# Interleaving matmuls across PSUM banks in a split-precision encoder on eight cores

## Chip, cores and metric

One Trainium2 chip; the same program runs on its 8 cores, each on 128 of the 1024 samples. The metric is the device time in microseconds of the slowest core.

## The reference, cut to what matters

Two encoders, real and imaginary (`er`, `ei`), each 2048 → 2048 → 2048, feed a complex attention over N = 4 positions of width D = 512, an output projection, a pairwise interference stage and a small dense tail:

```python
def enc(W1, b1, g, be, W2, b2):
    h = jax.nn.gelu(_ln(x @ W1.T + b1, g, be), approximate=False)
    return (h @ W2.T + b2).reshape(Bsz, N, D)
sr = enc(er_W1, ...); si = enc(ei_W1, ...)
...
out_r = jnp.einsum('bhnm,bhmd->bhnd', w, vr)...
attn_r = out_r @ Wo_r.T + bo_r
attn_i = out_i @ Wo_i.T + bo_i
R = jnp.einsum('bnd,ned->bne', attn_r, int_Wr) - jnp.einsum('bnd,ned->bne', attn_i, int_Wi)
I = jnp.einsum('bnd,ned->bne', attn_r, int_Wi) + jnp.einsum('bnd,ned->bne', attn_i, int_Wr)
...
h = jnp.maximum(h @ W_top1 + b_top1, 0.0)
h = jnp.maximum(h @ W_top2 + b_top2, 0.0)
y = h @ W_top3
```

## The kernel before

Every engine's program is written out by hand as one block, with semaphores; nothing is scheduled by a tool, so the order of the code is the order of each queue.

**Weights.** All weights arrive as units of 1 MB (128 partitions × 2048 float32), loaded by SyncE (L330) into a ring of six slots, `raw`. A slot is free again once the unit has been split (`released`, on `w_lo_ready`). Splitting makes two reduced-precision words of each weight: ScalarE casts half a unit to `w_hi` (`split_hi`, L398), VectorE subtracts to get `w_lo` (`split_lo`, L678). The words stand in a ring of seven halves (`WORDS`); ScalarE may overwrite a half once the matmuls that read it have signalled `w_used`.

**Encoder layers.** `layer_unit(layer, e, k)` multiplies contraction tile k of the input by its weight unit. The unit's 2048 output columns are four chunks of 512, each with its own PSUM bank (`bank(4 * e + c)`); `low_banks` in the profile are banks 0 to 3, `high_banks` 4 to 7. Every product is three matmuls (`THREE = ((0, 0), (0, 1), (1, 0))`: high × high, high × low, low × high), so there are 12 matmuls of 128×512 per unit and 768 in the 64 units of two layers and two encoders. A half of a unit (two chunks, six matmuls) starts after one wait on `w_lo_ready`, and its last matmul signals `w_used`. The chunk loop is outside the loop over `THREE`: three matmuls go to one bank, then three to the next. `layer_bias` closes each bank with two matmuls and signals `g_done`.

**Projections.** `values` (L1037) and `query_key` (L1050) put 12 matmuls in a row into one bank. They are not touched.

**Output projection.** `project_out(part, kts, mts)` computes the attention output's transposed projection. For contraction tile kt, each output tile mt in `mts` gets its three matmuls into its own bank (banks 4 to 7 for part 0; banks 0, 3, 1, 2 for part 1). At kt = 3 the third matmul of each mt signals `o_done`, and ScalarE evicts that bank with the bias (`a_out`, L513) into `a_re` (part 0) or `a_im` (part 1). TensorE's order at the end of this stage is

```python
project_out(0, (3,))
turn_o(7)
interfere(0, (2,))
project_out(1, (3,), (0, 1, 2))
project_out(1, (0, 1, 2, 3), (3,))
interfere(1, (2,))
for s in range(2 * N):
    interfere(s, (0, 1) if s < 2 else (2, 0, 1))
```

`interfere(0, (2,))` (L1140) waits for all four `a_re` (`a_ready` ≥ 4). ScalarE's queue holds `a_out(0, 0..3)`, then `o_out(7)` (L508), then `a_out(1, 0..3)`. VectorE finishes `o_low(7)` (L797), which `project_out(1, (3,), ...)` needs, and then does two additions per mt in `sum_parts` (L804: `a_sum`, L806: the difference in place), both waited for in full by the products 0 and 1 of `interfere(0, ...)` (`as_ready` ≥ 8).

Of the kernel before, what the change touches and what calls it, by code (L numbers as in the profile page):

```python
# [28 lines left out]
P = 128  # L29
# [10 lines left out]
DT = D // P  # L40
# [53 lines left out]
THREE = ((0, 0), (0, 1), (1, 0))  # L94
# [20 lines left out]
def build_program(nc):  # L115
# [28 lines left out]
    with ExitStack() as ctx:  # L144
# [3 lines left out]
        def sem(name):  # L148
            return ctx.enter_context(nc.semaphore(name))
# [91 lines left out]
        def bank(i):  # L241
            return (low_banks if i < 4 else high_banks)[:, (i % 4) * D:(i % 4 + 1) * D]
# [17 lines left out]
        S = {name: sem("s_" + name) for name in names}  # L260
# [7 lines left out]
        def words(h):  # L268
            return w_hi[:, h % WORDS, :], w_lo[:, h % WORDS, :]
# [10 lines left out]
        def h_of(e, word):  # L280
            return hs[:, 2 * e + word, :].rearrange("p (k b) -> p k b", k=KT)
# [702 lines left out]
        def _(pe):  # L984
# [5 lines left out]
            def layer_unit(layer, e, k):  # L990

                u = ENC[layer][e] + k
                x = (x_hi, x_lo) if layer == 0 else (h_of(e, 0), h_of(e, 1))
                for half in range(2):
                    h = 2 * u + half
                    w = words(h)
                    pe.wait_ge(S["w_lo_ready"], h + 1)
                    for chunk in range(2):
                        c = 2 * half + chunk
                        for j, (a_, b_) in enumerate(THREE):  # L1000
                            mm = pe.matmul(bank(4 * e + c), x[a_][:, k, :], w[b_][:, chunk * 512:(chunk + 1) * 512],  # L1001
                                           start=k + j == 0, stop=False)
                    mm.then_inc(S["w_used"], 1)
# [97 lines left out]
            def project_out(part, kts, mts=range(DT)):  # L1101
                for kt in kts:
                    h = 2 * (WO + part) + kt // 2
                    w = words(h)
                    pe.wait_ge(S["w_lo_ready"], h + 1)
                    pe.wait_ge(S["o_rest"], TURNS.index(2 * kt + part) + 1)
                    if part:

                        pe.wait_ge(S["o_rest"], 8 if 3 in mts else 6)
                        pe.wait_ge(S["x1_copied"], 1)  # L1110
                    else:
                        pe.wait_ge(S["score_free"], 4 * DT)
                    for mt in mts:
                        at = slice(kt % 2 * 512 + mt * P, kt % 2 * 512 + (mt + 1) * P)
                        for j, (a_, b_) in enumerate(THREE):
                            mm = pe.matmul(bank(O_I_BANK[mt] if part else 4 + mt), w[a_][:, at], o_t[:, b_, part, kt, :],  # L1116
                                           start=kt + j == 0, stop=kt == DT - 1 and j == 2)
                        if kt == DT - 1:
                            mm.then_inc(S["o_done"], 1)

            def interfere(s, products=(2, 0, 1)):
                half, n = divmod(s, N)
# [79 lines left out]
            for e in range(2):  # L1202
                for k in range(KT):
                    if e == 0 and k % 4 == 0:
                        pe.wait_ge(S["x_lo_ready"], k // 4 + 1)
                    layer_unit(0, e, k)
                    if ZT_AFTER[0] <= ENC[0][e] + k < ZT_AFTER[0] + 4:
                        turn_z(0, ENC[0][e] + k - ZT_AFTER[0])
                layer_bias(0, e)
            for k in range(KT):  # L1210
                if k % 4 == 0:
                    pe.wait_ge(S["h_lo_ready"], k // 4 + 1)
                layer_unit(1, 0, k)
                if ZT_AFTER[1] <= G2_R + k < ZT_AFTER[1] + 4:
                    turn_z(1, G2_R + k - ZT_AFTER[1])
            layer_bias(1, 0)
            for k in range(KT):
                if k % 4 == 0:
                    pe.wait_ge(S["h_lo_ready"], 4 + k // 4 + 1)
                layer_unit(1, 1, k)  # L1220
                if S_T_AFTER <= G2_I + k < S_T_AFTER + N:
                    turn_s(0, G2_I + k - S_T_AFTER)
# [25 lines left out]
            top_x(2)  # L1248
            turn_o(3)
            project_out(0, (0, 1))  # L1250
            turn_o(4)
            top_x(3, (0, 1))
            turn_o(5)
            top_x(3, (2, 3))
            project_out(0, (2,))
            project_out(1, (0, 1, 2), (0, 1))
            turn_o(6)
            project_out(1, (0, 1, 2), (2,))
# [42 lines left out]
            for kt in range(DT):  # L1301
                pe.wait_ge(S["z2_t_ready"], kt + 1)
                for mt in range(DT):
                    mm = pe.matmul(bank(4)[:, mt * P:(mt + 1) * P], w[:, kt, mt * P:(mt + 1) * P],
                                   tb[:, kt * P:(kt + 1) * P], start=False, stop=kt + mt == 2 * DT - 2)
# [4 lines left out]
            for kt in range(DT):  # L1310
                pe.wait_ge(S["h1_t_ready"], kt + 1)
                mm = pe.matmul(bank(5)[:, 0:TOP2], tc[:, kt * P:(kt + 1) * P], w[:, kt, :], start=kt == 0, stop=kt == DT - 1)
# [72 lines left out]
```

## Time and profile before

| what | value |
|---|---|
| runs of the kernel, us | 474.83, 495.6, 476.28 |
| median of them | 476.28 us |
| profiled execution, span of its slowest core (4) | 470.1 us |
| spans of the other cores | 462.7 to 469.8 us |
| own time of the profiled execution | not listed; the two shorter runs are 4.7 and 6.2 us above its span |
| PE, busy | 416.0 us (88%), 1874 matmuls |
| PEld, weight loads | 330.8 us (70%), 1874 |
| DVE / ACT busy | 339.4 us / 274.9 us |
| DMA | 95.85 MB, mean 204 GB/s |

A time of a run includes what lies before the first and behind the last instruction, so it stands above the span. PE's busy time overstates the work: a matmul's row is drawn from its start to its modelled end, and neighbours overlap. The distance from one start to the next is what a matmul takes in a stream. DVE is VectorE, ACT is ScalarE, POOL is GpSimd, SP is SyncE.

### The profile page before, as it was taken

To read this page: it belongs to the slowest core of one execution; us is meant where nothing else is said; L and a number is where in the kernel's file an instruction comes from. 1 tells how busy PE (TensorE), PEld (TensorE's weight loads), DVE (VectorE), ACT (ScalarE), POOL (GpSimd) and SP (SyncE) were. 2 spreads that over 40 slices of the span, in tenths; PEclk is the share of its full clock that TensorE was granted. 3 is DMA by queue.
4 is the path that set the end of the run, shared out by engine and by line. 5 is a ranking of instruction groups with operands and counts; after the bars stand their busy time and mean duration, and the time that the engine had idled before them with its cause. 6 is when DMAs were issued, how large, how long until landed. Compare 5 with 4: busy or idle time off the path is not lost.

```text
span 470.1 us, 5039 instructions; the slowest of 8 cores (462.7 to 470.1 us)
## 1 busy us (share of the span) xinstructions
PE 416.0 (88%) x1874; PEld 330.8 (70%) x1874; DVE 339.4 (72%) x495; ACT 274.9 (58%) x399; POOL 43.6 (9%) x37
## 2 busy tenths in 40 slices
PE   2489999989999999999999999997969982989992
PEld 1266667777788778888788888765757872878971
DVE  2276987958995897976625695999785589988510
ACT  3265866999889988765775787650815222221320
POOL 2300000000000000000000000010022374422000
PEclk9689999999999998999999999998979996999998
DMA  7999999999999999999943033000381442210000
GB/s 185 284 346 308 340 342 340 343 331 326 333 339 338 343 343 346 337 330 333 346 158 113 15 109 144 0 2 0 107 336 49 178 180 91 89 46 0 1 1 0
DMA packets 14224, 95.85 MB, mean 204 GB/s; under 512 B 1876, under 2 KB 1892, under 8 KB 2932
## 3 DMA queue, kind: packets, MB, share of 16 engines
q1 hardware_dynamic: 13832, 94.94, 59.7%
q0 software_dynamic: 368, 0.59, 0.5%
q8 instruction: 15, 0.25, 0.2%
q14 instruction: 9, 0.07, 0.1%
HBM read 95.52 MB, written 0.00 MB: 203 GB/s over the span
## 4 chain that ended last, share of the span: by engine, by line
PE 36%; DMA 27%; DVE 21%; ACT 8%; issue 6%; SPq 0%; DVEq 0%; ACTq 0%
DMA raw<-w1r 11%; PE low_banks L1001 8%; DMA raw<-w1i 6%; PE low_banks L1050 6%; DMA raw<-w2i 6%; PE high_banks L1001 4%; DVE w_lo L678 4%; PE low_banks L1037 3%; DMA raw<-w_split 3%; ACT w_hi L398 2%; DVE att_tmp L786 2%; PE high_banks L1116 2%; PE low_banks L1116 2%; DVE w_att L772 2%; PE high_banks L1062 2%
## 5 line engine op out<-in xcount | busy, mean ns | idle before, releaser
L678 DVE TENSOR_TENSOR w_lo<-raw,w_hi 128x1024 fp32r<-128x1024 f32 x144 | 169.4, 1220 | 57.5 <-ACT w_hi L398 57.3
L398 ACT CAST w_hi<-raw 128x1024 fp32r<-128x1024 f32 x144 | 143.3, 1047 | 43.0 <-DMA raw<-w1r 16.0
L1001 PE MATMUL low_banks<-w_hi,x_hi 128*128 128x512 f32 x64 | 28.2, 441 | 21.2 <-DVE w_lo L678 21.2
L1001 PE MATMUL high_banks<-w_hi,hs 128*128 128x512 f32 x128 | 42.0, 404 | 0.0
L1001 PE MATMUL low_banks<-w_hi,hs 128*128 128x512 f32 x128 | 41.8, 399 | 0.0
L1050 PE MATMUL low_banks<-hs,w_hi 128*128 128x512 f32 x128 | 39.8, 392 | 0.0
L1001 PEld LDWEIGHTS low_banks<-w_hi,x_hi 128*128 128x128 f32 x64 | 13.0, 203 | 28.7 <-DVE w_lo L678 13.9
L377 POOL TENSOR_TENSOR sup<-raw 128x1024 f32<-128x1024 f32 x1 | 2.9, 2880 | 286.2 <-PE low_banks L1050 286.2
L1001 PEld LDWEIGHTS low_banks<-w_hi,hs 128*128 128x128 f32 x128 | 24.0, 188 | 7.0 <-DVE w_lo L678 1.3
L1001 PEld LDWEIGHTS high_banks<-w_hi,hs 128*128 128x128 f32 x128 | 24.7, 193 | 5.6 <-issue 0.4
L1001 PE MATMUL high_banks<-w_hi,x_hi 128*128 128x512 f32 x64 | 26.4, 413 | 2.2 <-DVE w_lo L678 2.2
L1050 PEld LDWEIGHTS low_banks<-hs,w_hi 128*128 128x128 f32 x128 | 24.0, 188 | 5.0
L1001 PE MATMUL low_banks<-w_lo,x_hi 128*128 128x512 f32 x64 | 26.5, 414 | 0.0
L1001 PE MATMUL low_banks<-w_hi,x_lo 128*128 128x512 f32 x64 | 26.4, 413 | 0.0
L534 ACT ACTIVATE n_then_cos<-ri 128x256 f32<-128x256 f32 x8 | 3.3, 416 | 38.1 <-DVE ri L816 38.1
L1001 PE MATMUL high_banks<-w_lo,hs 128*128 128x512 f32 x64 | 25.5, 399 | 0.0
L1001 PE MATMUL high_banks<-w_lo,x_hi 128*128 128x512 f32 x64 | 25.0, 391 | 0.0
L1001 PE MATMUL high_banks<-w_hi,x_lo 128*128 128x512 f32 x64 | 25.0, 391 | 0.0
L1001 PE MATMUL low_banks<-w_lo,hs 128*128 128x512 f32 x64 | 25.0, 391 | 0.0
L1050 PE MATMUL low_banks<-hs,w_lo 128*128 128x512 f32 x64 | 24.9, 389 | 0.0
L475 ACT ACTIVATE k_st<-low_banks,cols_sb 64x512 f32<-64x512 f32 x24 | 16.4, 685 | 8.2 <-PE low_banks L1050 8.0
L1037 PE MATMUL low_banks<-w_hi,hs 128*128 128x512 f32 x64 | 20.8, 396 | 0.0
(190 smaller groups left out, 794.8 us busy)
## 6 DMA issues: line engine op xcount, KB each, us to landing
raw<-w1i SPq DMA_DIRECT2D x16, 1024.0 KB, 15.1
raw<-w2r SPq DMA_DIRECT2D x16, 1024.0 KB, 13.1
raw<-w2i SPq DMA_DIRECT2D x16, 1024.0 KB, 14.5
raw<-w_plain SPq DMA_DIRECT2D x16, 1024.0 KB, 5.8
raw<-w1r SPq DMA_DIRECT2D x15, 1024.0 KB, 16.7
raw<-w_split SPq DMA_DIRECT2D x8, 1024.0 KB, 15.8
z<-x SPq DMA_DIRECT2D x4, 256.0 KB, 16.8
raw<-w1r SPq DMA_DIRECT2D x2, 512.0 KB, 6.7
```

The lines of the kernel that those rows point to most:

```text
L377: pool.tensor_tensor(sum_of(s), w[:, 0:HALF], w[:, HALF:UNIT], ALU.add).then_inc(S["sum_made"], 1)
L398: act.copy(words(h)[0], unit_raw(u)[:, half * HALF:(half + 1) * HALF]).then_inc(S["w_hi_ready"], 1)
L475: return act.activation(dst[rows_out, :].rearrange("p (g n b) -> p g n b", g=GROUPS, n=N), src[rows_in, :].rearrange("p (n g b) -> p g n b ...
L534: act.activation(cos[:, n, at], ri[:, 0, n, at], ACT.Square)
L678: dve.tensor_tensor(lo, unit_raw(u)[:, half * HALF:(half + 1) * HALF], hi, ALU.subtract)\
L772: a = c.step(dve.tensor_tensor(w_att[dst, n, :, 2 * ft:2 * ft + 2].rearrange("p m h -> p h m"), mag_g[src, g], inv_g[src, g].unsqueeze(2). ...
L786: b = c.step(dve.tensor_tensor(att_tmp[:, n].rearrange("p m (h d) -> p m h d", h=2), v, w, ALU.mult))
L1001: mm = pe.matmul(bank(4 * e + c), x[a_][:, k, :], w[b_][:, chunk * 512:(chunk + 1) * 512], start=k + j == 0, stop=False)
L1037: mm = pe.matmul(fill_bank(f), s_of(part, a_)[:, kt, n * P:(n + 1) * P], w[b_][:, i * 512:(i + 1) * 512], start=kt + j == 0, stop=kt == 3 ...
L1050: mm = pe.matmul(fill_bank(f), w[a_][:, which, kt, :], s_of(part, b_)[:, kt, :], start=kt + j == 0, stop=kt == 3 and j == 2)
L1062: mm = pe.matmul(dst[:, h], q_st[:, ft % 2, h, g * P:(g + 1) * P], k_st[:, ft % 2, h, :, g * P:(g + 1) * P], start=True, stop=True)
L1116: mm = pe.matmul(bank(O_I_BANK[mt] if part else 4 + mt), w[a_][:, at], o_t[:, b_, part, kt, :], start=kt + j == 0, stop=kt == DT - 1 and j ...
```

## The change

In `layer_unit` the loop over the three products goes outside and the loop over the half's two chunks inside: the six matmuls of a half are the same, with the same operands, but go to the two banks in turn. In `project_out` the three products go outside the loop over the output tiles: with four, three or two output tiles the matmuls go round as many banks. A call with one output tile keeps its order. Since the last matmul of every bank now falls in the last round (j = 2), `o_done` is signalled there.

```diff
                     pe.wait_ge(S["w_lo_ready"], h + 1)
-                    for chunk in range(2):
-                        c = 2 * half + chunk
-                        for j, (a_, b_) in enumerate(THREE):
+                    for j, (a_, b_) in enumerate(THREE):
+                        for chunk in range(2):
+                            c = 2 * half + chunk
                             mm = pe.matmul(bank(4 * e + c), x[a_][:, k, :], w[b_][:, chunk * 512:(chunk + 1) * 512],
                                            start=k + j == 0, stop=False)
                     mm.then_inc(S["w_used"], 1)
...
-                    for mt in mts:
-                        at = slice(kt % 2 * 512 + mt * P, kt % 2 * 512 + (mt + 1) * P)
-                        for j, (a_, b_) in enumerate(THREE):
+                    for j, (a_, b_) in enumerate(THREE):
+                        for mt in mts:
+                            at = slice(kt % 2 * 512 + mt * P, kt % 2 * 512 + (mt + 1) * P)
                             mm = pe.matmul(bank(O_I_BANK[mt] if part else 4 + mt), w[a_][:, at], o_t[:, b_, part, kt, :],
                                            start=kt + j == 0, stop=kt == DT - 1 and j == 2)
-                        if kt == DT - 1:
-                            mm.then_inc(S["o_done"], 1)
+                            if kt == DT - 1 and j == 2:
+                                mm.then_inc(S["o_done"], 1)
```

## Rows read from the trace of the kernel before

**Rows 1.** Spans and granted TensorE clock of the cores

```profile
die 0 (median of its cores): 466.9 us, clock 0.962
die 1 (median of its cores): 466.5 us, clock 0.960
```

**Rows 2.** The page's 40 slices of the span: DMA, tenths busy

```profile
DMA  7999999999999999999943033000381442210000
```

**Rows 3.** Windows of core 4: engines, clock, DMA share

```profile
120.00:150.00 30.00, 30.00 (x137) 23.97 (x136) 26.32 (x28) 25.93 (x31) 0.00 (x0) 1.00 0.99 339
...
240.00:270.00 30.00, 29.85 (x133) 24.56 (x132) 17.45 (x40) 21.08 (x29) 0.00 (x0) 1.00 0.22 76
```

**Rows 4.** The chain of waits, core 4: start, length, what

```profile
103.63 20.58 PE high_banks L1001 x84
...
209.46 15.97 DMA raw<-w_split
...
238.30 10.89 PE low_banks L1050 x48
```

**Rows 5.** Matmul timeline, one unit of layer 1, core 4

```profile
103.63 0.50 PE L1001 MATMUL high_banks<-w_hi,x_hi 128*128 128x512 f32 x1 [1.51 <-DVE w_lo L678]
...
104.21 0.39 PE L1001 MATMUL high_banks<-w_hi,x_lo 128*128 128x512 f32 x1
104.44 0.40 PE L1001 MATMUL high_banks<-w_hi,x_hi 128*128 128x512 f32 x1
104.67 0.39 PE L1001 MATMUL high_banks<-w_lo,x_hi 128*128 128x512 f32 x1
104.90 0.39 PE L1001 MATMUL high_banks<-w_hi,x_lo 128*128 128x512 f32 x1
105.13 0.39 PE L1001 MATMUL high_banks<-w_hi,x_hi 128*128 128x512 f32 x1
```

**Rows 6.** The page's first part: busy time and instructions of each engine

```profile
PE 416.0 (88%) x1874; PEld 330.8 (70%) x1874; DVE 339.4 (72%) x495; ACT 274.9 (58%) x399; POOL 43.6 (9%) x37
```

**Rows 7.** Timeline of core 4 around the last output projections

```profile
350.91 0.39 PE L1116 MATMUL high_banks<-o_t,w_lo 128*128 128x512 f32 x1
...
351.35 2.73 ACT L513 ACTIVATE a_re<-high_banks,cols_sb 128x512 f32<-128x512 f32 x4 [3.82 <-PE high_banks L1116]
...
352.28 0.39 PE L1116 MATMUL high_banks<-o_t,w_lo 128*128 128x512 f32 x1
...
354.17 1.97 PE L1140 MATMUL high_banks<-sup,a_re 128*128 128x256 f32 x8 [0.39 <-issue]
...
355.79 0.81 PE L1116 MATMUL low_banks<-o_t,w_hi 128*128 128x512 f32 x2
...
356.44 0.40 PE L1116 MATMUL low_banks<-o_t,w_lo 128*128 128x512 f32 x1
...
357.60 0.69 DVE L804 TENSOR_TENSOR a_sum<-a_re,a_im_then_difference 128x512 f32<-128x512 f32 x1 [2.16 <-ACT a_im_then_difference L513]
...
360.98 0.69 DVE L806 TENSOR_TENSOR a_im_then_difference<-a_im_then_difference,a_re 128x512 f32<-128x512 f32 x1
360.99 0.69 ACT L513 ACTIVATE a_im_then_difference<-low_banks,cols_sb 128x512 f32<-128x512 f32 x1 [2.04 <-PE low_banks L1116]
...
361.71 0.69 DVE L804 TENSOR_TENSOR a_sum<-a_re,a_im_then_difference 128x512 f32<-128x512 f32 x1
```

**Rows 8.** The same timeline while the clock was low

```profile
345.68 1.11 PE L1075 MATMUL low_banks<-ident,o_last 128*128 128x128 f32 x4 [4.03 <-DVE o_last L791]
...
347.44 0.63 PE L1116 MATMUL low_banks<-o_t,w_lo 128*128 128x512 f32 x1
...
348.73 0.63 PE L1116 MATMUL low_banks<-o_t,w_lo 128*128 128x512 f32 x1
```

**Rows 9.** Window of core 4 with the low clock

```profile
346.00:350.00 4.00, 4.00 (x12) 3.23 (x11) 4.00 (x6) 0.69 (x1) 0.00 (x0) 0.50 1.01 428
```

## The prediction

> **What bounds the kernel now.** First the cores: the two dies stand level, 466.9 and 466.5 us at clocks of 0.962 and 0.960, so nothing is disturbed and the slowest, core 4, can stand for all [rows 1]. Then the page's forty slices: the DMA row is at 9 from the second slice to the twentieth, which tells that the transfers are full in the first half and mostly idle behind it [rows 2]. But PE looks full in both halves, so the two must be told apart. The window from 120 to 150 us has PE busy for all of its 30 us and a DMA share of 0.99; the window from 240 to 270, in the projections, has PE equally busy with a DMA share of 0.22 [rows 3]. So I turned to the chain of waits. In the encoder it goes through the weight loads in most places (its last leg there is 15.97 us of DMA), through PE where layer 1 hands over to layer 2, as in the leg of 20.58 us, and comes back to DMA before the encoder ends at about 225 us [rows 4]. PE falls behind there and catches up, and the loads never pause for it. Behind 225 us the chain is PE, ACT and DVE, taking turns.
>
> **The encoder half of the change.** It touches 768 matmuls, adds none, removes none, moves no wait and no signal: the last matmul of each half still carries `w_used`, and both chunks' words are covered by the one wait ahead of them. What can change is the price of one matmul. The trace holds both forms already. In a unit of layer 1 the bank changes at every third matmul: it changes at 104.44 and at 105.13 [rows 5]. From 104.21 to 104.44, across a change, it is 0.23 us; from 104.44 to 104.67 and from there to 104.90, within one bank, 0.23 each; from 104.90 to 105.13, across the next, 0.23. The projections, where 12 matmuls in a row stay in one bank, took 10.89 us for 48 [rows 4], which is 0.227 each. So staying in a bank costs nothing and leaving it costs nothing, within the 10 ns that the timeline resolves. I take zero for a switch. The bounds: below, at the low clock three matmuls took 1.29 us (347.44 to 348.73 [rows 8]), 0.43 each at a granted clock of 0.50 [rows 9], which is 512 cycles of 1.2 GHz; at 2.4 GHz the same cycles are 0.213 us, so the most there is to win is 0.014 us each. Above, the largest step at full clock in these rows is the first of the unit: 103.63 to 104.21 is 0.58 us for two steps, or 0.35 and 0.23 [rows 5]; that is 0.12 above the usual, where a unit has just been waited for and not at a change of bank.
>
> Fewer weight loads would be another gain, as two neighbours now share their stationary operand. But the first two of the three matmuls share theirs in `layer_unit` already, and the page counts as many loads as matmuls, 1874 of each [rows 6]. The change merely makes more neighbours that share and load again: zero.
>
> Even a gain would be covered. PE's slack is small but real: 12 × 0.227 = 2.72 us per unit, and a unit of 1.05 MB at the 339 GB/s of the full window [rows 3] takes 3.1 us. Saving 0.014 us on each matmul shortens PE's catching up and leaves the loads where they were. The cover for a loss is (3.1 - 2.72) / 12 = 0.03 us per matmul in the mean, and less where PE is catching up.
>
> The Trainium skill has a rule on either side. "Perfetto Trace Analysis", section Matmul Optimizations, wants all eight PSUM banks in use, for parallelism; here they are in use before and after, and equal spacing on both sides of a change of bank says that the order among them gives nothing. "TensorE: Matmul & The Clock Gate", section "A second HAM failure mode: psum-queue depth-cycling", tells of a kernel that cycled through banks and had TensorE's clock swing between its two levels; here the encoder changes banks four times a unit already, and its full window has a granted clock of 1.00 [rows 3].
>
> **The output projection half.** The matmuls cost what they did, but `o_done` moves. This is the one thing on the path, so it is worked from the timeline [rows 7].
>
> Part 0, kt = 3: twelve matmuls. Before, the first bank is done with the third matmul (start 350.91), and ACT's four evictions start 0.44 us later at 351.35 and take 2.73 us, just as fast as PE fills banks. After, the first bank is done with the ninth (the slot that starts at 352.28): six slots, 1.37 us, later. All four banks then are done within four matmuls, but ACT still needs 2.73 us, so the fourth `a_re` comes 1.37 us later, at 355.45 instead of 354.08. TensorE's next step, the products of L1140, waits for all four: 354.17 becomes 355.54. Behind them ACT has `o_out(7)`, whose result L797 turns into what the matmuls at 355.79 wait for: it moves by 1.37 us too, and so do these matmuls, to 357.16.
>
> Part 1: nine matmuls over three banks, then twelve into the fourth, in one bank as before. The first bank was done with the third matmul (356.44), and is now with the seventh: four steps, 4 × 0.227 = 0.91 us later on top. ACT's evictions have room, as the fourth of them was 4 us behind the first. VectorE has none: its first addition started at 357.60, the sixth at 360.98, a pace of 0.676 us, and the seventh at 361.71, right behind the sixth and just as the last eviction (360.99) was over. It was full, and only just kept up. After, the first addition starts at 357.60 + 1.37 + 0.91 = 359.88, and the seventh at 359.88 + 6 × 0.676 = 363.94, while the last eviction is over at 360.99 + 0.69 + 1.37 = 363.05. So VectorE is late next, and the products 0 and 1 of `interfere(0)` start 363.94 - 361.71 = 2.2 us later. From there on every step of the interference stage hangs on this one, and nothing that runs beside it (the loads of its weights, GpSimd's sums) was waited for in the chain. The earlier calls of `project_out` have no signals inside: zero.
>
> **Sum.** Encoder 0, weight loads 0, matmul price 0, part 0 +1.37, part 1 and VectorE +0.86: +2.2 us. The profiled span of 470.1 becomes 472.3. The median of the runs shown is 6.2 us above that span, so the forecast is 476.28 + 2.2 = 478.5 us. A measurement of this kernel tells about 2% (9.5 us) from no change.
>
> **Rivals.**
> 1. *The bank matters after all and alternating gives the 0.014 us back.* Against it speaks the equal spacing on both sides of a change [rows 5]. On the path are at most the 96 matmuls of the output projection: 96 × 0.014 = 1.3 us, so 477.2. If the loads gave way as well, all 864 matmuls would give 12.1 us, which is the far end and needs the DMA legs of the chain not to count.
> 2. *The late hand-over is absorbed.* ACT might evict faster than 0.68 us each when all banks stand ready, or a wait behind it might hold the slack. For it: ACT was paced by PE before, so its own limit isn't shown. Against: its row says 0.69 for a single one. That gives 476.3.
> 3. *The clock falls in the new gap.* PE will idle from about 353.8 to 355.5, 1.7 us, and again some 1.5 us before the additions are done. Before, an idle time of 1.51 us left the spacing at 0.23 [rows 5], and one of 4.03 us [rows 8] was followed by a clock of 0.50 [rows 9]. The new gap is nearer to the first. Twelve matmuls at the low level cost 12 × (0.43 - 0.23) = 2.4 us more: 480.9.
> 4. *Slower: switching at every matmul costs.* Each unit has 8 switches more. The cover is 3.1 - 2.72 = 0.38 us a unit, so this decides from 0.38 / 8 = 0.05 us a switch. At the upper bound of 0.12 us a unit of PE's work becomes 2.72 + 0.96 = 3.68 us, 0.58 over the loads, and 64 units cost 37 us: 515. The same outcome follows if the clock doesn't hold: 12 matmuls at the low clock's 0.43 are 5.16 us, 2.1 over the loads, so 4 or 5 of the 64 units at that level would already cost the 9.5 us that can be told, and all of them 132. The Trainium skill's section on depth-cycling, named above, would have it so. The trace bears out neither, since the kernel before switches every third matmul at a clock of 1.00 [rows 3].
>
> **Chances.** The forecast 0.68, the first rival 0.09, the second 0.09, the third 0.08, the fourth 0.06. The range: 478.5 with 1.5 us for runs that differ, down to 475.0 for the first two, up to 483.0 for the third with the same allowance. Faster by over 2% only at the far end of the first rival: 0.02. Slower by over 2%, the fourth: 0.06. Within: 0.92.
>
> **What would show it.** Right: spacing of L1001 at 0.227 us as before, the encoder ending at the same time, the evictions of `a_re` starting some 1.4 us later against the stage's start, seven additions without a gap behind a later first one, and PE idle before L1140 of about 1.75 us in place of 0.39. Wrong: a spacing other than 0.227, a clock under 1.00 in windows where it was full, or a DMA share under 0.98 in the encoder.

## The result, and the profile after

The changed kernel took 477.19 us (median of 21 runs, 474.77 the lowest) and the kernel before, in the same series, 474.83 us (21 runs, 471.79 the lowest). The ratio is 1.0047, with a 95% interval of 1.003 to 1.0064: slower by 2.2 us, a small loss that is clear of the noise. (A few runs of each, in which the cores of one die had a lower clock, are left out of this ratio and of those below, and one kernel below, with one run of six left, has no ratio for it.)

The cores first, to be held against [rows 1]. The profiled execution's slowest core took 475.3 us; the dies' medians are 2.4 and 2.8 us later than before, at the same clock.

```profile
die 0 (median of its cores): 469.3 us, clock 0.962
die 1 (median of its cores): 469.3 us, clock 0.964
```

The encoder is where it was. The page's DMA row is full from the second slice to the twentieth, as in [rows 2]:

```profile
DMA  7999999999999999999932222000471452210000
```

Three windows of core 4, with the columns of [rows 3] and [rows 9]: PE full with a DMA share of 1.00 in the encoder, but at a clock of 0.94 where [rows 3] had 1.00; the same count of matmuls in the projections (133); and the same low clock behind the 4 us wait in the output projection, now at 348 to 352:

```profile
120.00:150.00 30.00, 30.00 (x131) 24.06 (x130) 24.79 (x27) 24.06 (x29) 0.00 (x0) 0.94 1.00 332
240.00:270.00 30.00, 29.86 (x133) 24.57 (x132) 16.96 (x39) 21.10 (x29) 0.00 (x0) 1.00 0.20 79
348.00:352.00 4.00, 4.00 (x12) 3.22 (x11) 3.97 (x7) 0.69 (x1) 0.00 (x0) 0.50 1.01 426
```

The 0.94 is one short stretch at a clock of 0.50, from 124.7 us on, with PE busy ahead of it. The kernel before has such stretches too, on core 4 at 176.4 us and on core 2 inside this very window:

```profile
120.00:150.00 30.00, 30.00 (x131) 24.12 (x130) 24.00 (x26) 23.58 (x30) 0.00 (x0) 0.94 1.00 331
```

Over the eight cores there are 15 of them before and 16 after between 40 and 220 us, and a core is at 0.50 for 6.3 and 6.8 of these 180 us in the mean. So the change didn't bring them.

The chain of waits has the same legs as [rows 4]: 20.57 us of PE for 84 matmuls where it had 20.58, the last load of the encoder ending at 226.0 us instead of 225.4, and 10.89 us for the 48 matmuls that the change doesn't touch:

```profile
101.85 20.57 PE high_banks L1001 x84
...
210.26 15.77 DMA raw<-w_split
...
238.89 10.89 PE low_banks L1050 x48
```

One unit of layer 1 on the timeline, to be held against [rows 5]. A row with x2 now is a pair in two banks, so a matmul takes half the distance between rows:

```profile
110.57 0.74 PE L1001 MATMUL high_banks<-w_hi,x_hi 128*128 128x512 f32 x2
111.15 0.63 PE L1001 MATMUL high_banks<-w_lo,x_hi 128*128 128x512 f32 x2
111.62 0.62 PE L1001 MATMUL high_banks<-w_hi,x_lo 128*128 128x512 f32 x2
112.08 0.63 PE L1001 MATMUL high_banks<-w_hi,x_hi 128*128 128x512 f32 x2
112.55 0.62 PE L1001 MATMUL high_banks<-w_lo,x_hi 128*128 128x512 f32 x2
113.00 0.62 PE L1001 MATMUL high_banks<-w_hi,x_lo 128*128 128x512 f32 x2
```

From 111.15 to 113.00 it is 0.47, 0.46, 0.47 and 0.45 us for two matmuls, 0.231 each. The first pair of the unit takes 0.58, the same 0.35 and 0.23 as before. Over all cores, from 40 to 235 us, the mean step from one matmul of L1001 to the next at full clock (steps of 0.21 to 0.245 us) is 0.2286 us both before and after. Every matmul changes bank now, and it neither costs nor gives.

What did move is the end of the output projection. Against [rows 7], the same events on core 4:

```profile
352.24 2.54 PE L1116 MATMUL high_banks<-o_t,w_hi 128*128 128x512 f32 x8
...
354.62 1.07 PE L1116 MATMUL high_banks<-o_t,w_lo 128*128 128x512 f32 x4
355.04 2.42 ACT L513 ACTIVATE a_re<-high_banks,cols_sb 128x512 f32<-128x512 f32 x4 [5.72 <-PE high_banks L1116]
...
357.56 1.96 PE L1140 MATMUL high_banks<-sup,a_re 128*128 128x256 f32 x8 [1.44 <-issue]
...
359.18 1.73 PE L1116 MATMUL low_banks<-o_t,w_hi 128*128 128x512 f32 x6
...
360.75 0.86 PE L1116 MATMUL low_banks<-o_t,w_lo 128*128 128x512 f32 x3
361.18 1.84 ACT L513 ACTIVATE a_im_then_difference<-low_banks,cols_sb 128x512 f32<-128x512 f32 x3 [3.14 <-PE low_banks L1116]
...
361.91 0.69 DVE L804 TENSOR_TENSOR a_sum<-a_re,a_im_then_difference 128x512 f32<-128x512 f32 x1 [3.08 <-ACT a_im_then_difference L513]
...
364.37 0.69 ACT L513 ACTIVATE a_im_then_difference<-low_banks,cols_sb 128x512 f32<-128x512 f32 x1 [1.34 <-PE low_banks L1116]
...
366.62 0.69 DVE L806 TENSOR_TENSOR a_im_then_difference<-a_im_then_difference,a_re 128x512 f32<-128x512 f32 x1
...
367.46 1.97 PE L1140 MATMUL high_banks<-raw,a_im_then_difference 128*128 128x256 f32 x8 [1.40 <-DVE a_im_then_difference L806]
```

The eight matmuls of j = 0 and 1 stand in one row, the four of j = 2, which finish the banks, in the next (354.62). The four evictions begin 0.42 us behind the first of these and take 2.42 us, where they had taken 2.73 in step with PE. L1140 starts 0.10 us after the last of them. Part 1 begins at 359.18, its j = 2 round at 360.75, the a_im evictions at 361.18, the additions at 361.91. The last eviction (364.37 + 0.69 = 365.06) is over well before the seventh addition starts, and the eighth starts at 366.62. VectorE is the last to be ready, and PE's products follow at 367.46.

Core 4 alone misleads by its low clock, which reached further into part 0 in this execution than before. So here are means over the eight cores, and over those cores alone on which the clock was back at 1.00 within 0.2 us of the start of the last L791, in us, of five distances: from the start of the last attention step (the last L791) to the first a_re eviction; the four a_re evictions; from the first a_re eviction to the first a_im eviction; from the first addition to the start of the eighth; and in all from that L791 to the first L814, where the interference stage begins.

```
                        L791 to   four     a_re to   eight      L791 to
                        a_re      evict.   a_im      additions  first L814
before, all             1.15      2.75     5.56      4.83       16.89
after, all              2.36      2.42     6.14      4.71       18.57
before, cores 1, 3, 6   0.67      2.77     5.57      4.83       16.42
after, 0, 1, 2, 6, 7    2.06      2.42     6.15      4.71       18.27
```

The stage became 1.68 us longer in this profile, and 1.85 us where the low clock doesn't reach into it. That second figure is the change's own. From the first L814 to the last instruction of VectorE the profiles have 95.07 us before and 95.38 after (94.8 to 95.8 over the cores), so what follows is shifted and hardly changed.

### The profile page after: what moved, and what is told of

The parts are those of the page before. It is cut to its first block, busy times and chain, and to the rows that moved or that the text cites. A ratio compares the mean times of both kernels' runs of the same rounds, so it can differ in the third digit from the quotient of the medians.

```text
span 475.3 us, 5039 instructions; the slowest of 8 cores (464.6 to 475.3 us)
## 1 busy us (share of the span) xinstructions
PE 419.6 (88%) x1874; PEld 332.6 (70%) x1874; DVE 339.5 (71%) x495; ACT 274.4 (58%) x399; POOL 43.3 (9%) x37
## 4 chain that ended last, share of the span: by engine, by line
PE 38%; DMA 26%; DVE 21%; ACT 8%; issue 5%; SPq 0%; DVEq 0%; ACTq 0%
DMA raw<-w1r 10%; PE low_banks L1001 9%; DMA raw<-w1i 6%; PE low_banks L1050 6%; DMA raw<-w2i 6%; PE high_banks L1001 4%; DVE w_lo L678 4%; PE low_banks L1037 3%; DMA raw<-w_split 3%; PE high_banks L1116 2%; PE high_banks L1140 2%; ACT w_hi L398 2%; DVE att_tmp L786 2%; DVE w_att L772 2%; PE high_banks L1062 2%
## 5 line engine op out<-in xcount | busy, mean ns | idle before, releaser
L1001 PE MATMUL low_banks<-w_hi,x_hi 128*128 128x512 f32 x64 | 22.9, 441 | 18.7 <-DVE w_lo L678 18.7
L1001 PE MATMUL low_banks<-w_hi,hs 128*128 128x512 f32 x128 | 37.8, 409 | 0.0
L1001 PE MATMUL high_banks<-w_hi,hs 128*128 128x512 f32 x128 | 36.6, 402 | 0.0
L1001 PEld LDWEIGHTS low_banks<-w_hi,x_hi 128*128 128x128 f32 x64 | 11.8, 204 | 25.7 <-DVE w_lo L678 12.5
L377 POOL TENSOR_TENSOR sup<-raw 128x1024 f32<-128x1024 f32 x1 | 2.9, 2864 | 286.8 <-PE low_banks L1050 286.8
L1001 PEld LDWEIGHTS low_banks<-w_hi,hs 128*128 128x128 f32 x128 | 23.8, 192 | 7.2 <-DVE w_lo L678 1.9
L1001 PEld LDWEIGHTS high_banks<-w_hi,hs 128*128 128x128 f32 x128 | 24.5, 194 | 5.4 <-issue 0.4
L1001 PE MATMUL high_banks<-w_hi,x_hi 128*128 128x512 f32 x64 | 21.4, 415 | 2.4 <-DVE w_lo L678 2.3
L1001 PE MATMUL low_banks<-w_lo,x_hi 128*128 128x512 f32 x64 | 21.2, 414 | 0.0
L1001 PE MATMUL low_banks<-w_hi,x_lo 128*128 128x512 f32 x64 | 21.1, 413 | 0.0
L1037 PE MATMUL low_banks<-w_hi,hs 128*128 128x512 f32 x64 | 20.8, 396 | 0.0
L1001 PE MATMUL high_banks<-w_lo,hs 128*128 128x512 f32 x64 | 20.5, 403 | 0.0
L786 DVE TENSOR_TENSOR att_tmp<-v_sb,w_att 128x512 f32<-128x512 f32 x32 | 20.0, 686 | 0.8
L1001 PE MATMUL low_banks<-w_lo,hs 128*128 128x512 f32 x64 | 20.4, 401 | 0.0
L1001 PE MATMUL high_banks<-w_lo,x_hi 128*128 128x512 f32 x64 | 19.9, 392 | 0.0
```

The lines of the kernel that those rows point to most:

```text
L786: b = c.step(dve.tensor_tensor(att_tmp[:, n].rearrange("p m (h d) -> p m h d", h=2), v, w, ALU.mult))
L1037: mm = pe.matmul(fill_bank(f), s_of(part, a_)[:, kt, n * P:(n + 1) * P], w[b_][:, i * 512:(i + 1) * 512], start=kt + j == 0, stop=kt == 3 ...
```

## The experiments

My theory was that the alternation of banks has no price at all, and that the loss is the two later hand-overs of the output projection, one for one. The rivals were a price or a gain of the alternation itself, and slack in the hand-over. Every ratio is against the kernel before on the same chip in the same series. The first three and the fifth ran together; there the kernel before took 478.94 us.

**Only the encoder alternates.** `project_out` keeps its old order; the diff is the first hunk of the change alone.

> Only layer_unit alternates between the two banks of a half; project_out has its old order. Theory (the whole cost is the later hand-over in the output projection): time as before, ratio 1.000 within 0.002, spacing of the encoder's matmuls 0.227 us, products of the interference stage start as long after the last attention step as before (16.9 us from it to the first L814). Rival (switching at every matmul costs): ratio above 1.002, with the encoder's end later than before. Rival (alternating saves 0.014 us a matmul): spacing 0.213 us, ratio still 1.000 because the loads set the encoder's end.

478.74 us, ratio 1.0004 (0.9981 to 1.0028); L791 to first L814 16.87 us, and 16.42 on the three cores with the clock back. The larger part of the change by far, 768 matmuls, does nothing.

**Only the output projection alternates.** The second hunk alone.

> Only project_out goes round the banks; the encoder has its old order. Theory: the whole loss, ratio 1.003 to 1.006 (+1.7 to +2.2 us), with the first a_re eviction about 1.3 us later and the first a_im eviction about 1.8 us later against the last attention step. Rival (the loss comes from the encoder's order): ratio 1.000.

481.37 us, ratio 1.0053 (1.0031 to 1.0074); L791 to first L814 18.97 us, 2.08 more than in the profile before (18.27 on the two cores with the clock back, as after the whole change). The first a_re eviction came 1.6 us later and the first a_im eviction 2.2, where I had expected 1.3 and 1.8, as the low clock reached further on six of the eight cores. The whole loss is here. The timeline of its slowest core has the a_re evictions and the wait behind them, as in the changed kernel:

```profile
360.12 2.42 ACT L513 ACTIVATE a_re<-high_banks,cols_sb 128x512 f32<-128x512 f32 x4 [5.47 <-PE high_banks L1116]
...
362.64 1.53 PE L1140 MATMUL high_banks<-sup,a_re 128*128 128x256 f32 x6 [1.44 <-issue]
```

PE sat idle for 1.44 us before L1140, where it had 0.39 [rows 7].

**Both alternate, but the last contraction tile keeps the old order.**

```diff
-                    for j, (a_, b_) in enumerate(THREE):
-                        for mt in mts:
+                    old = kt == DT - 1
+                    order = [(j, mt) for mt in mts for j in range(3)] if old else [(j, mt) for j in range(3) for mt in mts]
+                    for j, mt in order:
+                        a_, b_ = THREE[j]
...
```

> Both parts of the change, but at the last contraction tile (kt = 3) project_out keeps the old order, so each bank is finished, signalled and evicted as before, while 768 encoder matmuls and the projection's kt = 0 to 2 still alternate. Theory: ratio 1.000 within 0.002, a_re evictions paced by TensorE again (2.73 us for four). Rival (alternation itself costs): most of the loss stays, ratio about 1.004.

478.62 us, ratio 0.9999 (0.9978 to 1.002). All the bank alternation that carries no signal is in, and the loss is gone. L791 to first L814 is 17.16 us, 0.27 more than before, all of it ahead of the first a_re eviction, where the low clock reached further; on the one core with the clock back it is 16.39. The evictions are paced by PE again (2.74 us on its slowest core), and the idle time before the products of `interfere(0, (2,))` is back at 0.39:

```profile
357.52 2.74 ACT L513 ACTIVATE a_re<-high_banks,cols_sb 128x512 f32<-128x512 f32 x4 [3.83 <-PE high_banks L1119]
...
360.36 1.97 PE L1143 MATMUL high_banks<-sup,a_re 128*128 128x256 f32 x8 [0.39 <-issue]
```

**Only part 1's hand-over is late.** As above with `old = kt == DT - 1 and part == 0`.

> As the changed kernel, but part 0 keeps the old order at kt = 3; only part 1's hand-over (three banks, nine matmuls) is late. Theory: the a_re evictions are where they were, with 2.7 us for four; the first a_im eviction is 0.9 us later against them; the additions lose the wait for the last bank (0.1 us), so the first L814 comes 0.8 us later than in the kernel before against the last attention step. Ratio 1.0017, which the timing can hardly tell from 1. Rival (part 1 has slack): first L814 unchanged.

479.31 us against 478.75, ratio 1.0018 (0.9996 to 1.0041); first L814 17.58 us after L791, 0.69 us more than before. On its slowest core:

```profile
358.74 2.76 ACT L513 ACTIVATE a_re<-high_banks,cols_sb 128x512 f32<-128x512 f32 x4 [3.98 <-PE high_banks L1119]
...
361.60 1.97 PE L1143 MATMUL high_banks<-sup,a_re 128*128 128x256 f32 x8 [0.39 <-issue]
...
365.22 1.85 ACT L513 ACTIVATE a_im_then_difference<-low_banks,cols_sb 128x512 f32<-128x512 f32 x3 [3.13 <-PE low_banks L1119]
...
365.94 0.69 DVE L804 TENSOR_TENSOR a_sum<-a_re,a_im_then_difference 128x512 f32<-128x512 f32 x1 [3.07 <-ACT a_im_then_difference L513]
```

The a_re evictions are in step with PE again (2.76). From the first a_re to the first a_im eviction it is 6.48 us, 0.92 more than the 5.56 before, to be compared with 4 × 0.227 = 0.91 by count of slots. The additions give back 0.12 of it, 4.71 for 4.83, since they no longer wait for the last eviction. The 0.8 that I expected was 0.69 because of the start: 1.03 us to the first eviction where the profile before had 1.15, which is the reach of the low clock and not of the change; on the three cores with the clock back the stage took 17.21 us, 0.79 more than the 16.42 before. The timing alone doesn't tell this ratio from 1; the split rests on the trace.

**The hand-over made earlier instead of later**, in the kernel before:

```diff
-            project_out(0, (3,))
             turn_o(7)
+            project_out(0, (3,))
 
-            interfere(0, (2,))
             project_out(1, (3,), (0, 1, 2))
             project_out(1, (0, 1, 2, 3), (3,))
-            interfere(1, (2,))
+            interfere(0, (2,))
             for s in range(2 * N):
-                interfere(s, (0, 1) if s < 2 else (2, 0, 1))
+                interfere(s, (0, 1) if s < 1 else (2, 0, 1))
...
             o_out(6)
+            o_out(7)
             for mt in range(DT):
                 a_out(0, mt)
-            o_out(7)
```

> The kernel before with its hand-over made earlier instead of later: the last transpose turn_o(7) goes ahead of project_out(0, (3,)), o_out(7) goes ahead of a_out(0, ...) on ScalarE, and the products interfere(0, (2,)) and interfere(1, (2,)) go behind part 1's last matmuls, the second one into the s = 1 step. Theory (this hand-over is on the path one for one): the first a_im eviction comes about 2.0 us earlier, the eight additions follow without a gap, and the time falls by 2 us, ratio 0.996. Rival (slack in this place takes it up): ratio 1.000; then the loss of the change would have another cause too.

477.12 us, ratio 0.996 (0.9938 to 0.9982): 1.9 us won. L791 to first L814 is 15.40 us, 1.49 less than before; the mean span of the cores, over the runs of the ratio, fell by 1.97 us. The first a_im eviction comes 2.83 us after the first a_re eviction instead of 5.56, but that one comes 1.3 us later than before, because PE takes the transpose of the last attention step first: 2.14 us after L791 on the two cores whose clock was back before it. So the first a_im eviction comes 1.5 us earlier, not the 2.0 expected. On cores 2 and 4 part 0 also ran at the low clock, and there it is 3.18 us to the first a_re eviction. The seams between the evictions of core 4, the slowest, show it:

```profile
357.71 0.69 DVE L791 TENSOR_TENSOR o_last<-att_tmp 128x512 f32<-128x512 f32 x1
...
360.90 0.69 ACT L513 ACTIVATE a_re<-high_banks,cols_sb 128x512 f32<-128x512 f32 x1 [0.59 <-PE high_banks L1116]
...
361.92 2.07 ACT L513 ACTIVATE a_re<-high_banks,cols_sb 128x512 f32<-128x512 f32 x3 [0.34 <-PE high_banks L1116]
...
363.98 2.05 ACT L513 ACTIVATE a_im_then_difference<-low_banks,cols_sb 128x512 f32<-128x512 f32 x3
...
364.70 0.69 DVE L804 TENSOR_TENSOR a_sum<-a_re,a_im_then_difference 128x512 f32<-128x512 f32 x1 [3.62 <-ACT a_im_then_difference L513]
...
369.50 0.69 DVE L806 TENSOR_TENSOR a_im_then_difference<-a_im_then_difference,a_re 128x512 f32<-128x512 f32 x1
```

Between the first eviction's start (360.90) and the second's (361.92) lie 1.02 us, three matmuls at 0.34 in the mean, between the 0.43 of the low clock and the 0.23 of the full one. Then ACT goes from a_re to a_im without a pause, and VectorE adds from 364.70 on.

**The same, a second time on another chip, and with TensorE kept busy ahead of it.** Here the kernel before took 471.04 us.

> The earlier hand-over alone, a second time on this chip, to be compared with the run that keeps the clock: ratio 0.996 as before, granted clock 0.50 for some 4 us behind TensorE's wait.

469.87 us, ratio 0.9977 (0.9952 to 1.0002); L791 to first L814 15.12 us. The timed gain is at the edge of its interval this time; the mean span of the cores, over the runs of the ratio, fell by 1.55 us (463.14 from 464.69). Granted clock behind the wait 0.50, as expected:

```profile
346.00:350.00 4.00, 3.86 (x10) 2.46 (x8) 3.93 (x6) 0.69 (x1) 0.00 (x0) 0.50 1.00 420
```

```diff
             project_out(1, (0, 1, 2), (0, 1))
+            for _ in range(16):
+                pe.matmul(bank(1)[:, 0:P], ident[:, :], ident[:, :], start=True, stop=True)
             turn_o(6)
```

> The kernel with the earlier hand-over, and in the 4 us in which TensorE waits ahead of turn_o(6) sixteen products of the identity with itself into bank 1, whose result nobody reads (added work, no change of the outputs). Theory (the hand-over runs at the low clock because TensorE idled 4.03 us ahead of it, and is on the path one for one): the granted clock stays at 1.00 through the part from the last transposes but one to the a_im evictions, the first a_re eviction comes 1 to 1.5 us earlier against the last attention step, and the ratio falls from 0.996 to about 0.993. Rival (the low clock there is hidden behind VectorE and ScalarE): ratio 0.996 as before.

470.5 us, ratio 1.0003 (0.9976 to 1.003); L791 to first L814 16.22 us. This missed: filling the wait didn't win 1.4 us but lost the gain. Two windows of its core 3, from 346 to 350 and from 351 to 353.5 us:

```profile
346.00:350.00 4.00, 2.72 (x13) 2.00 (x13) 3.91 (x7) 0.69 (x1) 0.00 (x0) 1.00 1.01 424
351.00:353.50 2.50, 2.31 (x8) 2.02 (x9) 0.57 (x2) 0.69 (x1) 0.87 (x2) 0.52 0.18 75
```

The clock stayed at 1.00 where it had been 0.50, and fell to 0.52 in the next part. The timeline says why (the first row is VectorE's, the last ScalarE's):

```profile
343.31 2.73 DVE L791 TENSOR_TENSOR o_last<-att_tmp 128x512 f32<-128x512 f32 x1
...
346.09 0.66 PE L1075 MATMUL low_banks<-ident,o_last 128*128 128x128 f32 x4 [0.47 <-DVE o_last L791]
...
351.19 1.12 PE L1075 MATMUL low_banks<-ident,o_last 128*128 128x128 f32 x4 [2.38 <-DVE o_last L791]
...
353.63 0.69 ACT L513 ACTIVATE a_re<-high_banks,cols_sb 128x512 f32<-128x512 f32 x1 [0.59 <-PE high_banks L1116]
```

The transposes of `turn_o(6)` and part 1's products were done early, but `turn_o(7)` needs the last attention step, which VectorE finishes on its own schedule. So PE waited 2.38 us there, on all eight cores. On six of them the clock then fell, and PE ran the transposes, part 0's last products and the seams between the a_re evictions at the low clock. In the mean of all it is 2.76 us to the first a_re eviction, against 2.20 in the run without the filling, and 3.30 us for the four evictions, against 2.76: these two are the whole 1.1 us. On cores 1 and 7 the clock stayed at 1.00 after the same wait. Core 1:

```profile
350.00:354.00 4.00, 3.36 (x17) 2.88 (x18) 1.33 (x2) 2.67 (x4) 2.39 (x2) 1.00 0.44 162
```

```profile
350.64 0.66 PE L1075 MATMUL low_banks<-ident,o_last 128*128 128x128 f32 x4 [2.38 <-DVE o_last L791]
...
352.01 2.75 ACT L513 ACTIVATE a_re<-high_banks,cols_sb 128x512 f32<-128x512 f32 x4
```

These two cores answer what the mean can't. With the clock up all through, L791 to first L814 took 15.03 us, against 16.62 on the other six and 15.12 in the mean of the run without the filling. So in that run the low clock cost 0.1 us of this stage and not 1.4: it is hidden behind VectorE's last attention step, as the rival said, and the filling moved it to where it isn't.

**The price of a bank with nothing to hide it.** A fourth product per group binds the encoder to TensorE. With `FOUR = THREE + ((1, 1),)` in `layer_unit`, once in the order of before, once with the chunk loop inside; in the series of the kernel with part 1 late (the kernel before at 478.75 us).

> The kernel before with a fourth product (low x low) in every encoder group, 16 matmuls a unit in place of 12, bank by bank as before. It computes the same sums a little more exactly. It is the base for the next run: TensorE now needs 16 x 0.227 = 3.63 us a unit against 3.1 us for its load, so the encoder should be bound by TensorE (DMA share well under 0.98), and the time should be 20 to 35 us over the kernel before, about 505.

536.18 us, ratio 1.1208. Two windows of its slowest core and two steps of its timeline:

```profile
70.00:100.00 30.00, 30.00 (x115) 24.12 (x114) 19.26 (x21) 16.46 (x17) 0.00 (x0) 0.84 0.82 282
160.00:190.00 30.00, 30.00 (x133) 24.91 (x132) 18.72 (x19) 24.22 (x32) 0.00 (x0) 0.91 0.68 242
```

```profile
75.58 0.43 PE L1002 MATMUL low_banks<-w_hi,x_hi 128*128 128x512 f32 x1
75.84 0.43 PE L1002 MATMUL low_banks<-w_lo,x_hi 128*128 128x512 f32 x1
```

PE is full and DMA has a share of 0.68 to 0.82: bound by TensorE, as wanted. The time is 31 us over what I had expected. The clock accounts for it: granted 0.84 to 0.91 in these windows, with a step of 0.26 us (75.58 to 75.84). At 0.262 us 16 matmuls are 4.19 us, 1.1 over the load of 3.1, and 64 units of it are 70 us at most; at 0.227 they would be 34. The 57 us measured lie between, and a core had the lower of these clocks, 0.81, for 96 of the 180 us from 40 to 220 in the mean.

> The same four products, with the two banks in turn: 1024 encoder matmuls of which nearly every one changes bank, in an encoder that TensorE bounds, so nothing hides their price. Theory (the bank order has no price): same time as the run with four products bank by bank, within 1.5 us, spacing 0.227 us. Rival (alternating saves 0.014 us each): 10 to 14 us less. Rival (a switch costs): 768 switches more, so each 0.01 us shows as 7.7 us more.

```profile
70.00:100.00 30.00, 30.00 (x116) 24.13 (x115) 18.91 (x22) 16.67 (x18) 0.00 (x0) 0.85 0.77 275
160.00:190.00 30.00, 30.00 (x130) 24.88 (x129) 18.16 (x19) 24.51 (x32) 0.00 (x0) 0.91 0.74 251
```

Lowest time 534.10 us against 535.26; median 537.46 against 536.18. The mean span over the eight cores is 527.2 to 530.2 us in five of its six runs (545.4 in the sixth, which took 571 us), and 527.2 to 531.8 in the four of the other. A gain of 10 to 14 us isn't there. These times alone bound a price less tightly, as so few runs tell 2 or 3 us at best, some 0.003 us for each of 768 more changes. The trace is sharper: the steps at full clock are 0.2281 us against 0.2280, and those at the clock of 0.81 are 0.2626 us in both.

## Why the prediction was right

**The encoder: right.** Forecast 0; measured ratio 1.0004 for it alone, the same step (0.2286 us in both profiles), the same DMA row up to the twentieth slice, the same leg of PE in the chain. Two reasons had been given, an equal price and the cover by the loads. The four-product pair showed that the first holds by itself, since there the cover was gone. The second is thinner than I had it, as its price came from rows at full clock: on the chip of the first series the encoder ran at these clocks, with PE without a gap,

```profile
70.00:100.00 30.00, 30.00 (x119) 24.13 (x119) 24.75 (x26) 24.02 (x28) 0.00 (x0) 0.85 1.00 344
...
190.00:220.00 30.00, 30.00 (x132) 24.89 (x132) 25.93 (x24) 21.68 (x24) 0.00 (x0) 0.91 1.00 342
```

and 12 steps of 0.26 us are 3.1 us, as long as a unit's load. It didn't matter, because there was nothing to cover.

**Weight loads: right.** Before and after have 1874 loads for 1874 matmuls, although in the encoder each stationary operand is now used two or four times in a row.

**Part 0's hand-over: right in kind, too large.** I had the first eviction six slots (1.37 us) later, and all behind it by as much. The first eviction did come 1.39 us later where the low clock is out of the way. But the four evictions took 2.42 us instead of 2.77: they start 0.58 us apart when all banks stand ready, and 0.68 or 0.69 had been PE's pace and not ScalarE's. The second rival had named that, as a reason for no change at all; it is worth 0.35 us. PE idled 1.44 us before L1140, where I had 1.75. So the term of 1.37 is 1.04: the step that I had wrong is that ScalarE would still need 2.73 us.

**Part 1's hand-over and VectorE: right.** Forecast +0.91 for the first eviction less 0.05 for the wait that goes away; measured +0.92 and -0.12, with only this hand-over late, which makes 0.80. VectorE was next, as said: its seventh addition starts at 365.90, right behind the sixth and 0.8 us after the last eviction is over.

**The clock in the new gap: didn't fall.** PE idled 1.44 us and, before the products 0 and 1, 1.40 us, and the last steps of part 1 and L1140's eight rows (1.96 us, before 1.97) ran at full speed. On all eight cores the clock was at 1.00 from the end of the low stretch behind the 4 us wait until after this stage. The rival had 8%. One sign that I had named for being wrong did appear, a clock under 1.00 in a window where it was full (0.94 from 120 to 150 us on core 4). It was a bad sign to name: the kernel before has the same dips at other places, as shown above.

**The sum.** 1.04 + 0.80 = 1.84 us, and 1.85 by the trace on the cores with the clock back (1.68 in the mean of all after, 2.08 with the projection alone, the difference being how far the low clock reaches into part 0). It is 2.2 us by the ratio, whose interval is 1.4 to 3.0. That the ratio gives just the 2.2 of the forecast is luck, as the sum had 0.35 us too much. The forecast of 478.5 stood 1.3 us over the 477.19 measured, because its base, 476.28, was the median of three runs, and 21 runs have 474.83. And the 2% that the prediction took a measurement to tell was far too coarse: the interval of the ratio is 0.2% to either side. The profile after is also 3 us longer than the one before, of which 1.7 are the stage; the rest lies in the encoder's end (221.2 us instead of 220.7 in the mean), and in the stages behind, 0.3 up to VectorE's last and 0.6 after it. In the four kernels of the first series these last two were 94.95 to 95.09 us and 7.2 to 7.4, below the profile after, so I take this rest for the difference between executions.

**Two expectations of the experiments missed:** the time with four products (the clock), and the filling of PE's wait (the slow stretch was moved, not removed, and there was 0.1 us to win and not 1.4). The distances expected of the projection alone and of the earlier hand-over were off by 0.3 to 0.5 us, as said there.

**Banks and the clock.** In the encoder that alternates at every matmul the granted clock was 0.94 to 1.00 in windows of 30 us from 40 to 220 us, and before it was 0.94 to 1.00 as well. In the pair with four products a core was at 0.50 for 6.7 us of these 180 bank by bank and for 4.8 in turn, and at 0.81 for 96 and 91 us. So changing bank at every matmul brought no more of the low clock. The Trainium skill ("TensorE: Matmul & The Clock Gate", section "A second HAM failure mode: psum-queue depth-cycling") ties such a swing to small idle times of PE between groups in a kernel that cycles through banks. In the pair PE had no idle time over 0.3 us in this stretch, so the fourth rival, which took the change of bank alone for the cause, isn't borne out; whether the rule holds where PE does idle between groups, no run here shows.

## What to carry to other kernels

Here the order of the matmuls had no price of its own; what it changed is when the first result is complete. Interleave accumulation groups only where nobody waits for the first of them: here all banks still alternate for free up to the last contraction tile, and group by group at the last one keeps the hand-over. And before giving a stage more speed, look who sets its end: moving the hand-over earlier won 0.4% in one series and 0.2% in another, the second at the edge of its interval. Raising the clock ahead of the last attention step had 0.1 us to win, as VectorE set the pace there, and lost 1.6 us of the stage on the six cores where the low clock came behind it instead.

## What the runs showed of the hardware

- A change of bank from one matmul to the next costs nothing that these runs can show: 0.2286 us a matmul with a change at every one and with one at every third, 0.2281 and 0.2280 in the four-product pair at full clock, 0.2626 in both at a clock of 0.81.
- ScalarE's evictions of 128×512 start 0.58 us apart where the banks stand ready (2.42 us for four), though a single row says 0.69.
- The granted clock can differ between chips for the same kernel, without idle time of PE to explain it. The kernel with the earlier hand-over ran on two: on one a core was at a clock of 0.81 for 78 of the 180 us from 40 to 220 in the mean, on the other at no time. The kernel before took 478.94 us on the one and 471.04 on the other. Steps at 0.81 are 0.263 us. A fourth product per group, on the first of these chips, made the time at 0.81 96 us, where the kernel with the encoder alternating had 87.
- A wait of PE of 4.03 us was followed by a clock of 0.50 for some 4 us, and waits of 1.40 and 1.44 us by none. The wait of 2.38 us, in the kernel with the filling, was followed by a clock of 0.50 on six cores and of 1.00 on two.
- While GpSimd adds up weights (L377, 2.4 to 3.2 us), the first VectorE addition or product of two SBUF operands that starts meanwhile takes some 2 us longer: L790 3.25 us instead of 1.22, L791 2.71 to 2.73 instead of 0.69, L786 2.86 instead of 0.69. Each of the eight cores shows one such case in the attention stage, before and after. L797, which reads PSUM, took its 0.75 us beside the same work of GpSimd. The slowed ones lie ahead of the last L791, and so outside the distances measured here.
